# A relational graph network on one core: count units and dense blocks dealt out anew over the items

## The chip, the cores and the metric

One Trainium2 chip, one core. The metric is the device time in microseconds of one launch; the kernel before took 5596.32 us (median of 3 runs, 5590.29 to 5598.12).

## The reference

Three layers over 6,250 nodes of 256 floats and 200,000 edges of 8 relations; destinations are sorted and crowd at the low nodes.

```python
def _rgcn_layer(x, W, root, bias, src, dst, seg):
    agg = jax.ops.segment_sum(x[src], seg, num_segments=N_REL * N_NODES)
    agg = agg.reshape(N_REL, N_NODES, -1)
    return jnp.einsum('rnd,rde->ne', agg, W) + x @ root + bias
...
dst = jnp.minimum((6250 * jax.random.uniform(key, (200000,)) ** 2.0).astype(jnp.int32), 49999)
...
seg = edge_type * N_NODES + dst
h = x
for l in range(N_LAYERS - 1):
    h = jax.nn.relu(_rgcn_layer(h, weights[l], roots[l], biases[l], src, dst, seg))
h = jax.nn.sigmoid(_rgcn_layer(h, weights[-1], roots[-1], biases[-1], src, dst, seg))
...
x = _layernorm(x + h)
```

## The kernel before

The nodes lie in 49 tiles of 128. Tiles 2 to 48 are windows: GpSimd gathers one row of the product table for each edge of a window, 128 rows (a chunk) at a time into 32 slots, and TensorE adds each chunk to the window's sum by a one-hot matmul; four chunks are a quad, which ScalarE names (copies its row numbers) before GpSimd may gather it. Tiles 0 and 1 hold the most edges and are done another way ("kind tile"). In layer 0 they come first, and items beside the windows build a table of counts, in units of two nodes: for every chunk that a unit touches VectorE makes two one-hot tiles and TensorE multiplies them. Two units are a stage, which is written (flushed) to DRAM; `STAGES_OF` says how many stages each item of layer 0 takes. In layers 1 and 2 the counts are read back in blocks of 7 source tiles and multiplied with h, 14 blocks for each of the two tiles, dealt out over the windows' items as `SHARES` says; then the tile is summed in an item of its own. A block comes in two parts, with one buffer each, loaded from ScalarE's queue in the middle of its naming. TensorE also makes the next layer's products in every item of layers 0 and 1.

Of the kernel before, what the change touches and what calls it, by code (L numbers as in the profile page):

```python
# [49 lines left out]
KT = 2  # L50
# [2 lines left out]
BATCH = 2  # L53
STAGE = BATCH * PAIR
STAGES_HELD = 6
STAGES_OF = 6 * (3,) + 12 * (2,) + 22 * (1,)
HOTS = 8
GROUP = 64
BLOCK = 7
NEAR = 4  # L60
SHARES = ((2, 2, 2, 1), (2, 2, 2, 1)) + 2 * (7 * (1,),)
BPLAN = 2
PACK = 11
AHEAD = 4
XNODES = 16
SPARE = 2
XWINDOWS = KT * P // XNODES
# [4 lines left out]
def relational_graph_layers(nc, x, src, dst, edge_type, weights, roots, biases, out):  # L72
# [3 lines left out]
    T = -(-N // P)  # L76
# [16 lines left out]
    STAGES = KT * P // STAGE  # L93
# [2 lines left out]
    BLOCKS = T // BLOCK  # L96
    FAR_T = BLOCK - NEAR
    BUILDS = len(STAGES_OF)
    FRONT = max(STAGES_OF.count(3), sum(len(share) for share in SHARES if 2 in share))
    ROW_X = T + 1  # L100
    PLANS = T + 1 + XWINDOWS + 1
    FIRST_X = T - sum(sum(hosts) for hosts in XHOSTS)
# [60 lines left out]
    with ctx:  # L163
# [293 lines left out]
        @block.sync  # L457
        def _(sp):

            sp.dma_start(xin[:, 0, :], x[0:P, :]).then_inc(x_in[0], 16)  # L460
            for k in range(KD):
                sp.dma_start(w_sb[:, 0, k, :].rearrange("p (r e) -> p r e", e=D),
                             weights[0, :, k * P:(k + 1) * P, :].rearrange("r k e -> k r e")).then_inc(w0_in, 16)
            sp.dma_start(root_sb[:, 0, :, :], roots[0].rearrange("(k p) e -> p k e", p=P)).then_inc(w0_in, 16)

            sp.wait_ge(pads, 1)
            for raw, given in ((src_r, src), (typ_r, edge_type), (dst_r, dst)):
                sp.dma_start(raw[:, 0:FB * P].rearrange("p (b e) -> p b e", e=P),
                             edge_view(given)).then_inc(edges_in, 16)
                sp.dma_start(raw[0:FULL - FB * P, FB * P:(FB + 1) * P],  # L470
                             given[FB * P * P:FULL * P].rearrange("(p e) -> p e", e=P)).then_inc(edges_in, 16)
                sp.dma_start(raw[FULL - FB * P:FULL - FB * P + 1, FB * P:FB * P + E - FULL * P],
                             given[FULL * P:E].rearrange("(p e) -> p e", p=1)).then_inc(edges_in, 16)
            sp.dma_start(bias_all[:, :, :].rearrange("p l e -> p (l e)"),
                         biases.rearrange("l e -> (l e)").partition_broadcast(P)).then_inc(bias_in, 16)

            sp.dma_start(xin[:, 1, :], x[P:2 * P, :]).then_inc(x_in[1], 16)

            def load_x(t, i):
                sp.wait_ge(xt_done, t + i - 1)  # L480
                sp.dma_start(xin[:, i, :], x[ds((t + i) * P, P), :]).then_inc(x_in[i], 16)

            with sp.Fori(2, EARLY - 2, 2) as t:
                for i in range(2):
                    load_x(t, i)

            sp.wait_ge(plan_ready, 1)
            rows = plan[0:1, :].rearrange("a (t k) -> a t k", k=PLAN)
            sp.dma_start(rows[:, ROW_X:PLANS, :], plan_x[0:XWINDOWS + 1, :]).then_inc(plan_in, 16)
            sp.dma_start(rows[:, 0:ROW_X, :], plan_c[0:T + 1, :]).then_inc(plan_in, 16)  # L490
            sp.dma_start(bplan[0:1, :].rearrange("a (u k) -> a u k", k=BPLAN), bplan_c[0:UNITS, :]).then_inc(plan_in, 16)
            load_x(EARLY - 2, 0)
            load_x(EARLY - 2, 1)
            load_x(EARLY, 0)
            for l in range(1, L):
                sp.dma_start(root_sb[:, l, :, :], roots[l].rearrange("(k p) e -> p k e", p=P)).then_inc(late_in, 16)

            def load_weights(l, loaded):
                for k in range(KD):
                    sp.dma_start(w_of(l, k, 0, RD).rearrange("p (r e) -> p r e", e=D),  # L500
                                 weights[l, :, k * P:(k + 1) * P, :].rearrange("r k e -> k r e")).then_inc(loaded, 16)

            for l in range(1, L - 1):
                load_weights(l, late_in)
            sp.wait_ge(plan_in, 48)
            x_total, _, total, _ = totals(sp)

            def tell_arrived(first, end):
                with sp.Fori(first, end, PAIRS) as s:
                    landed = sp.snap(s * (16 // PAIRS) + 16)  # L510
                    for i in range(SLOTS):
                        sp.wait_ge(gathered[i], landed)
                        if i % 2:
                            sp.sem_inc(arrived, 1)  # L514

            after_first = sp.snap(x_total + total)
            tell_arrived(0, after_first)
            sp.wait_ge(flushed, 16 * STAGES_OF.count(3) * 3)
            load_weights(L - 1, last_in)
            tell_arrived(after_first, sp.snap(x_total + total * L))  # L520

# [33 lines left out]
        def _(act):  # L555
# [92 lines left out]
            def next_store(l, s, t):  # L648
                n = (l + 1) * T + s
                r_store(n, t, rtab[(l + 1) % 2])  # L650
                for half in range(2):
                    y_store(n, t, half, ytab[(l + 1) % 2])
# [54 lines left out]
            def item(l, s, t, kind, g, s0):  # L707
                late = after_tile(l, s)
                blocks, after = (), (None,)
                if kind == "dense":  # L710
                    blocks = blocks_at(g, s, s0)
                    after = [lambda: load_block(l, g[0], blocks[0], 1), None]
                    if len(blocks) == 2:
                        after = [after[0], lambda: load_block(l, g[0], blocks[1], 0),
                                 lambda: load_block(l, g[0], blocks[1], 1)]

                def after_one():
                    if late and l == L - 1:
                        last_steps(s - 1, TILE[l][s - 1])
                    if isinstance(s, int) and s == 0:  # L720
                        act.wait_ge(r_stored, 16 * T * (l + 1))
                        if l > 0:
                            act.wait_ge(h_stored, 16 * T * l)
                            act.wait_ge(flushed, 16 * STAGES)
                    load_root(l, s, t)
                    if l < L - 1:
                        if not isinstance(s, int) or s >= 2:
                            h_store(l, s - 2, tile_of(l, s, t, 2))
                        if not isinstance(s, int) or s >= 3:
                            next_store(l, s - 3, tile_of(l, s, t, 3))  # L730
                    if l == 0 and not isinstance(s, int):
                        if kind == "build":
                            flush(t - 2, g)
                    elif l == 0 and s >= 2:
                        of = TILE[0][s - 2]
                        if KT <= of < KT + BUILDS:
                            flush(of, stage_run(of - KT))
                    if kind == "dense" and not late:
                        load_block(l, g[0], blocks[0], 0)
                    if kind == "tile" and l and 2 * g + 2 < GROUPS:  # L740
                        load_block(l, 2 * g + 2, 0, 0)

                if kind == "tile":
                    after_one()
                else:
                    name_rows(l, t, after_one, AHEAD if late else 1, after)
                if l == L - 1 and kind != "tile":
                    last_steps(s, t)

            for l in range(L):  # L750
                walk(act, l, item)
                if l < L - 1:
                    h_store(l, T - 2, TILE[l][T - 2])
                    next_store(l, T - 3, TILE[l][T - 3])
                    h_store(l, T - 1, TILE[l][T - 1])
                    next_store(l, T - 2, TILE[l][T - 2])
                    next_store(l, T - 1, TILE[l][T - 1])
            for s in range(T, T + 3):
                last_steps(s, None)
            act.wait_ge(o_stored, 16 * T)  # L760
# [416 lines left out]
        def _(pe):  # L1177
# [220 lines left out]
            def item(l, s, t, kind, g, s0):  # L1398
# [11 lines left out]
                if kind == "dense":  # L1410
                    blocks = blocks_at(g, s, s0)
                    if isinstance(s, int) and s == s0 and g[1] == 0:
                        open_group(l, g[0])
                    dense_part(l, g[0], blocks[0], 0)
                    dense = [None, lambda: dense_part(l, g[0], blocks[0], 1)]
                    if len(blocks) == 2:
                        dense += [lambda: dense_part(l, g[0], blocks[1], 0), lambda: dense_part(l, g[0], blocks[1], 1)]
                if not isinstance(s, int) or s >= 1:
                    if inner:
                        transpose_h(l, s - 1)  # L1420
# [39 lines left out]
```

## Time and profile before

| | |
|---|---|
| time, median of 3 runs | 5596.32 us |
| time of the profiled execution | 5590.57 us |
| its span | 5588.7 us |
| mean granted TensorE clock | 0.936 of full |
| TensorE busy | 4765.9 us, 85% |
| GpSimd busy | 3927.8 us, 70% |
| VectorE busy | 2163.4 us, 39% |
| gathers, of the product table and of x | 3744 and 320 |

Layer 0's items run from about 635 to 2330 us, layer 1's from there to about 4000, layer 2's to the end. The part ahead of 635 us makes the first products, the plans, and the sums of tiles 0 and 1 for layer 0. A gather counts as about 0.95 us of GpSimd's busy time, and some 0.3 us between two gathers are no busy time, so that GpSimd is at its full rate when it shows 76 of 100 us.

### The profile page before, as it was taken

To read this page: it belongs to the slowest core of one execution; us is meant where nothing else is said; L and a number is where in the kernel's file an instruction comes from. 1 tells how busy PE (TensorE), PEld (TensorE's weight loads), DVE (VectorE), ACT (ScalarE), POOL (GpSimd) and SP (SyncE) were. 2 spreads that over 40 slices of the span, in tenths; PEclk is the share of its full clock that TensorE was granted. 3 is DMA by queue.
4 is the path that set the end of the run, shared out by engine and by line. 5 is a ranking of instruction groups with operands and counts; after the bars stand their busy time and mean duration, and the time that the engine had idled before them with its cause. 6 is when DMAs were issued, how large, how long until landed. Compare 5 with 4: busy or idle time off the path is not lost.

```text
span 5588.7 us, 92875 instructions
## 1 busy us (share of the span) xinstructions
PE 4765.9 (85%) x15886; PEld 2903.8 (52%) x15887; DVE 2163.4 (39%) x4917; ACT 505.4 (9%) x1506; POOL 3927.8 (70%) x4072
## 2 busy tenths in 40 slices
PE   8999988888888899878999999889787988886665
PEld 4555544454555555445565555555454555554443
DVE  5121355655565555322233334344222222233333
ACT  2222100000000000000000000000000111111111
POOL 0665557777777777577777766777577777777776
PEclk9999978999999999999999999999989999998777
DMA  5655434455555565566866775555566766654443
GB/s 176 195 168 166 142 91 151 163 191 168 190 198 179 188 197 189 176 185 184 242 202 207 218 222 156 155 166 172 159 191 180 211 182 185 202 160 117 121 120 106
DMA packets 619577, 974.40 MB, mean 174 GB/s; under 512 B 198081, under 2 KB 443469, under 8 KB 619469
## 3 DMA queue, kind: packets, MB, share of 16 engines
q0 software_dynamic: 195072, 532.94, 32.8%
q10 hardware_dynamic: 410324, 428.61, 23.2%
q1 hardware_dynamic: 14073, 11.58, 0.7%
q8 instruction: 47, 0.77, 0.1%
q14 instruction: 61, 0.50, 0.0%
HBM read 728.76 MB, written 244.03 MB: 174 GB/s over the span
## 4 chain that ended last, share of the span: by engine, by line
PE 40%; POOL 30%; issue 16%; DMA 4%; DVEq 3%; DVE 3%; ACTq 2%; POOLq 1%; ACT 0%; SPq 0%
POOL gath L542 30%; PE bank L1274 18%; PE bank L1204 11%; PE bank L1370 6%; DMA gath<-ytab,rowslot 3%; PE bank L1197 2%; PE bank L1341 1%; PE bank L1389 1%; DVEq L372 1%; DVEq L405 1%; ACTq L372 1%; DVE hot L944 1%; DVEq L1051 1%; DVE key_hot L1053 1%; PE bank L1183 0%
## 5 line engine op out<-in xcount | busy, mean ns | idle before, releaser
L542 POOL DMA_INDIRECT gath<-ytab,rowslot x3744 | 3616.8, 966 | 1291.7 <-issue 1103.9
L1274 PE MATMUL bank<-gath,hot 128*128 x9328 | 2529.7, 419 | 573.6 <-SPq L514 435.1
L1274 PEld LDWEIGHTS bank<-gath,hot 128*128 128x128 f32 x9328 | 1830.6, 206 | 1194.6 <-issue 953.0
L944 DVE SCALAR_TENSOR_TENSOR hot<-node_no,base,dst_t 128x256 f32<-128x256 f32 x2142 | 1019.0, 485 | 1842.0 <-PE bank L1274 1808.9
L1370 PE MATMUL bank<-shared 128*128 128x512 f32 x1568 | 708.6, 604 | 39.8 <-DMA shared<-htab 25.8
L1204 PE MATMUL bank<-w_sb,h_t 128*128 128x512 f32 x1568 | 693.1, 595 | 0.0
L631 ACT COPY rowslot<-rows_t x936 | 180.8, 193 | 4093.4 <-PE bank L1274 3550.4
L542 POOL DMA_INDIRECT gath<-in_x,rowslot x320 | 308.2, 963 | 344.6 <-ACT rowslot L611 251.8
L1370 PEld LDWEIGHTS bank<-shared 128*128 128x128 f32 x1568 | 302.5, 195 | 387.4 <-issue 356.3
L1204 PEld LDWEIGHTS bank<-w_sb,h_t 128*128 128x128 f32 x1568 | 300.3, 191 | 336.2 <-issue 329.7
L1204 PE MATMUL bank<-shared,h_t 128*128 128x512 f32 x784 | 345.1, 593 | 0.0
L1006 DVE TENSOR_TENSOR s_sb<-bank,rin 128x256 f32<-128x256 f32 x147 | 62.4, 425 | 683.0 <-PE bank L1264 356.5
L1341 PE MATMUL bank<-key_hot,low_hot 128*128 x884 | 231.7, 355 | 110.5 <-DVE key_hot L1053 50.8
L1028 DVE COPY ystage<-bank 128x512 f32<-128x512 f32 x392 | 257.3, 684 | 153.0 <-PE bank L1204 152.6
L1204 PEld LDWEIGHTS bank<-shared,h_t 128*128 128x128 f32 x784 | 150.0, 191 | 167.3 <-issue 157.6
L1053 DVE TENSOR_SCALAR key_hot<-iota,unit_key,key_t 128x784 f16 x442 | 220.5, 499 | 0.0
L1341 PEld LDWEIGHTS bank<-key_hot,low_hot 128*128 x884 | 84.1, 97 | 252.1 <-issue 233.3
L944 DVE SCALAR_TENSOR_TENSOR hot<-node_no,base,key_t 128x256 f32<-128x256 f32 x190 | 90.9, 485 | 243.8 <-PE bank L1274 196.2
L1197 PE MATMUL bank<-root_sb,h_t 128*128 128x256 f32 x588 | 169.5, 413 | 10.8 <-DMA root_sb<-in_L_gnn_roots 6.7
L1074 DVE COPY shared<-bank 128x392 f32 (+1 forms) x256 | 132.5, 559 | 10.4 <-issue 9.0
L1051 DVE TENSOR_SCALAR low_hot<-iota,low_t 128x128 f16 x442 | 119.3, 270 | 40.9 <-issue 29.6
L573 ACT COPY ystage<-bank 128x512 f32<-128x512 f32 x196 | 114.5, 585 | 211.3 <-PE bank L1204 210.2
(202 smaller groups left out, 1029.0 us busy)
## 6 DMA issues: line engine op xcount, KB each, us to landing
ytab<-ystage ACTq DMA_DIRECT2D x294, 512.0 KB
gath<-ytab,rowslot POOLq DMA_INDIRECT x3744, 2.8
shared<-atab ACTq DMA_DIRECT2D x56, 1024.0 KB
atab<-shared ACTq DMA_DIRECT2D x64, 784.0 KB
shared<-atab ACTq DMA_DIRECT2D x56, 768.0 KB
shared<-htab ACTq DMA_DIRECT2D x56, 512.0 KB
shared<-htab ACTq DMA_DIRECT2D x56, 384.0 KB
rtab<-rstage ACTq DMA_DIRECT2D x147, 128.0 KB
```

Of the source, the lines that this page charges most:

```text
L542: pool.indirect_dma_start(out=gath[:, i, :], out_offset=None, in_=table, in_offset=bass.IndirectOffsetOnAxis(ap=rowslot[:, i:i + 1], axis= ...
L631: nc.scalar.copy(rowslot[:, ds((g & (PAIRS - 2)) * 2, 4)], rows_t[:, column((chunk + (g - first)) * 2, 4)]).then_inc(rows_ready, 1)
L944: V.scalar_tensor_tensor(hot[:, 2 * j:2 * j + 2, :], node_no[:, :].unsqueeze(1).broadcast_to([P, 2, P]), base[:, ds(row, 1)], given[:, col ...
L1028: V.tensor_copy(ystage[:, k * COLS:(k + 1) * COLS], ps_y[k][:, :]).then_inc(y_taken, 1)
L1051: V.tensor_scalar(flat(low_hot[:, ds(slot, 1), :]), iota_16[:, 0:P], low_t[:, column(c, 1)], None, ALU.is_equal)
L1053: V.tensor_scalar(flat(key_hot[:, ds(slot, 1), :]), iota_16[:, :], unit_key[:, ds(u, 1)], key_t[:, column(c, 1)], ALU.add, ALU.is_equal).t ...
L1074: made = V.tensor_copy(kept[:, :, :, seg:seg + R].rearrange("p a t s -> p (a t) s"), ps_count[d][:, 0:COUNT].rearrange("p (t r) -> p t r", ...
L1197: made = mm(ps_root[i], lhsT=h_t[:, i, k, :], rhs=root_sb[:, l, k, :], start=(k == 0), stop=(k == KD - 1))
L1204: made = mm(ps_y[g][:, :], lhsT=h_t[:, i, k, :], rhs=w_of(l, k, g * COLS, (g + 1) * COLS), start=(k == 0), stop=(k == KD - 1))
L1274: made = mm(acc[:, 0:D], lhsT=hot[:, i, :], rhs=gath_flat[:, ds(of[i], D)], start=False, stop=False)
L1341: made = mm(ps_count[d][:, 0:COUNT], lhsT=flat(low_hot[:, ds(slot, 1), :]), rhs=flat(key_hot[:, ds(slot, 1), d * COUNT:(d + 1) * COUNT]), ...
L1370: made = mm(ps_agg[k][:, :].rearrange("p (g s) -> p g s", s=SEGS), lhsT=blk_h[part][:, i, k * P:(k + 1) * P], rhs=blk_a[part][:, :, i, :], ...
```

## The change

`STAGES_OF` is made of 17 items with two stages (four units) and 30 with one (two units), over all 47 windows of layer 0, where it was 6 items with three, 12 with two, 22 with one, and 7 with none. In layers 1 and 2 the first group's 7 blocks are taken as 4, 3 and no longer as 2, 2, 2, 1, so that the 14 blocks of the first tile stand in six items and no longer in eight, and all that follows comes two windows earlier. After an item of a tile, three quads are named ahead in place of four. The last two flushes of the counts come after layer 0's last stores, and the load of the last layer's weights waits for all flushes. `FRONT`, which sets the least number of quads in the first windows, becomes 6 in place of 8.

```diff
-STAGES_OF = 6 * (3,) + 12 * (2,) + 22 * (1,)
+STAGES_OF = 17 * (2,) + 30 * (1,)
...
-SHARES = ((2, 2, 2, 1), (2, 2, 2, 1)) + 2 * (7 * (1,),)
+SHARES = ((4, 3), (2, 2, 2, 1)) + 2 * (7 * (1,),)
...
-AHEAD = 4
+AHEAD = 3
...
-    FRONT = max(STAGES_OF.count(3), sum(len(share) for share in SHARES if 2 in share))
+    FRONT = max(STAGES_OF.count(3), sum(len(share) for share in SHARES if max(share) > 1))
...
-            sp.wait_ge(flushed, 16 * STAGES_OF.count(3) * 3)
+            sp.wait_ge(flushed, 16 * STAGES)
             load_weights(L - 1, last_in)
...
                     after = [lambda: load_block(l, g[0], blocks[0], 1), None]
-                    if len(blocks) == 2:
-                        after = [after[0], lambda: load_block(l, g[0], blocks[1], 0),
-                                 lambda: load_block(l, g[0], blocks[1], 1)]
+                    if len(blocks) > 1:
+                        after = after[0:1]
+                    for b in blocks[1:]:
+                        after += [lambda b=b: load_block(l, g[0], b, 0), lambda b=b: load_block(l, g[0], b, 1)]
...
+                if l == 0:
+                    for of in TILE[0][T - 2:T]:
+                        if KT <= of < KT + BUILDS:
+                            flush(of, stage_run(of - KT))
...
-                    if len(blocks) == 2:
-                        dense += [lambda: dense_part(l, g[0], blocks[1], 0), lambda: dense_part(l, g[0], blocks[1], 1)]
+                    for b in blocks[1:]:
+                        dense += [lambda b=b: dense_part(l, g[0], b, 0), lambda b=b: dense_part(l, g[0], b, 1)]
```

## Rows read from the trace of the kernel before

**Rows 1.** Busy time by stretch, in layer 0; (x) is the number of instructions.

```profile
core 0: us, PE busy (x) PEld busy (x) DVE busy (x) ACT busy (x) POOL busy (x), PEclk, DMA share, GB/s
...
710.00:770.00 60.00, 48.31 (x157) 26.92 (x157) 32.62 (x88) 1.93 (x10) 35.66 (x37) 0.76 0.26 77
...
1190.00:1250.00 60.00, 50.12 (x194) 30.67 (x193) 36.97 (x92) 2.51 (x13) 45.75 (x47) 0.97 0.57 192
```

**Rows 2.** The same view, in layer 1.

```profile
2300.00:2400.00 100.00, 74.78 (x226) 42.78 (x225) 25.51 (x51) 3.48 (x18) 53.06 (x56) 0.90 0.57 176
2400.00:2500.00 100.00, 78.49 (x243) 49.18 (x242) 22.08 (x47) 3.68 (x19) 75.93 (x80) 0.91 0.65 190
...
2700.00:2800.00 100.00, 99.33 (x317) 57.96 (x316) 25.97 (x53) 3.67 (x19) 75.93 (x80) 1.00 0.79 234
...
3300.00:3400.00 100.00, 99.39 (x330) 59.29 (x328) 38.30 (x77) 3.29 (x17) 61.44 (x65) 1.00 0.57 174
```

**Rows 3.** The page's groups: the block matmuls (L1370) and the count matmuls (L1341).

```profile
L1370 PE MATMUL bank<-shared 128*128 128x512 f32 x1568 | 708.6, 604 | 39.8 <-DMA shared<-htab 25.8
...
L1341 PE MATMUL bank<-key_hot,low_hot 128*128 x884 | 231.7, 355 | 110.5 <-DVE key_hot L1053 50.8
```

## The prediction

> Two engines share the bound. GpSimd's gathers set the pace wherever they run at full rate, 80 in 100 us, 1.25 us each [rows 2]; where TensorE has more to do for a window than that, the slots fill and gathers are lost. What can be won is the lost gathers.
>
> Layer 0. At 710 us only 37 gathers fit in 60 us where 47 fit at 1190 [rows 1]: six units an item, the lowest nodes with the most chunks, with TensorE at a clock of 0.76 and waiting 50.8 us in all for VectorE's one-hots [rows 3]. Taking two of six units out of each of the first six items leaves some 15 fewer chunk visits in the first item and fewer in the next; at about 0.8 us a visit that is 12 us there and some 6 us in the next five. The units come back two an item in the last seven windows, where a visit is little beside the gathers: 3 us lost. The last flushes now lie between the layers, 3 us more. Net 12 us.
>
> Layer 1. TensorE is saturated from 2700 us on (99.33 of 100) and at 3300 only 65 of 80 gathers fit, 19 us lost, with more around the tile items, some 36 us in all by my estimate, while it is idle 25 and 21 us in the first two stretches [rows 2]. A block is 28 matmuls, 708.6 / 56 = 12.7 us [rows 3]. Two more in the first window and one more in the second put 38 us of work into that idle time, of which the layer's start and block loads spoil a third: 24 us less to wait for later.
>
> Layer 2 makes no products, TensorE has room: the new deal gives nothing, and three quads named in place of four may cost 4 us over the tile items.
>
> Sum: 5596 - 12 - 24 + 4 = 5564 us.
>
> The strongest way to slower: four blocks in one window, each part with a single buffer, make ScalarE wait in the middle of its naming for TensorE's block parts, so that gathers starve in the first windows of both layers, 15 us each, and the later flushes hold up layer 1's start: 5610 us.
>
> I predict 5564 us, range 5537 to 5589. Chances: faster 0.84, within 0.2% 0.11, slower 0.05.

## The result, and the profile after

| | before | after |
|---|---|---|
| median of 9 runs | 5595.87 us | 5576.06 us |
| range | 5590.29 to 5601.11 | 5568.29 to 5582.78 |
| ratio, 95% interval | | 0.9965 (0.9955 to 0.9975) |
| profiled execution, its time / its span | 5590.57 / 5588.7 us | 5568.29 / 5566.5 us |
| gathers of the product table | 3744 | 3744 |

The kernel became 19.8 us faster, 0.35%. The profiled execution of after is the fastest of its nine, 8 us under their median. Layer 0 is where profiles differ: in three kernels that deal its count units in the same way it took 1618.0 (this one), 1624.3 and 1627.2 us from its first to its last gather, so that some us of what is read below in layer 0 are spread.

The busy times of after, for the stretches of [rows 1] and [rows 2]; columns as there:

```profile
core 0: us, PE busy (x) PEld busy (x) DVE busy (x) ACT busy (x) POOL busy (x), PEclk, DMA share, GB/s
710.00:770.00 60.00, 48.66 (x173) 30.00 (x172) 33.85 (x88) 2.52 (x13) 41.96 (x43) 0.86 0.36 106
1190.00:1250.00 60.00, 49.60 (x182) 31.73 (x180) 33.88 (x84) 2.32 (x12) 45.96 (x47) 0.91 0.53 176
2300.00:2400.00 100.00, 74.45 (x218) 40.75 (x218) 19.75 (x39) 3.67 (x19) 53.16 (x56) 0.88 0.74 228
2400.00:2500.00 100.00, 92.23 (x282) 54.13 (x282) 20.91 (x44) 3.48 (x18) 76.01 (x79) 0.97 0.75 223
2700.00:2800.00 100.00, 92.79 (x322) 57.87 (x321) 35.69 (x72) 3.87 (x20) 73.47 (x77) 1.00 0.66 199
...
3300.00:3400.00 100.00, 89.13 (x318) 57.98 (x317) 43.02 (x88) 4.46 (x23) 75.52 (x78) 0.98 0.53 160
```

At 710 us 43 gathers fit where 37 did; at 3300 78 where 65 did. But TensorE, now fuller at 2400, is idle again at 2700 (92.79 of 100), where it was saturated before. The page's groups that answer to [rows 3], of after:

```profile
L1375 PE MATMUL bank<-shared 128*128 128x512 f32 x1568 | 711.4, 606 | 49.0 <-DMA shared<-htab 37.7
...
L1346 PE MATMUL bank<-key_hot,low_hot 128*128 x884 | 227.3, 348 | 114.9 <-DVE key_hot L1058 53.9
```

The gathers are the best clock of this kernel, since each layer has exactly 1248 of them. I took the start of each from the trace and set the two kernels against each other:

| start of a gather (us) | before | after | difference |
|---|---|---|---|
| layer 0, no. 1 | 660.6 | 660.1 | -0.5 |
| no. 105 | 825.8 | 807.1 | -18.7 |
| no. 365 | 1175.2 | 1138.3 | -36.9 |
| no. 1093 | 2108.8 | 2066.6 | -42.3 |
| no. 1248, its last | 2306.5 | 2278.1 | -28.4 |
| layer 1, no. 1 | 2337.7 | 2327.4 | -10.3 |
| its last | 3953.3 | 3931.6 | -21.7 |
| layer 2, no. 1 | 3983.8 | 3962.3 | -21.5 |
| its last | 5563.6 | 5542.1 | -21.5 |

So 42 us are won early in layer 0, 14 us are lost over its last seven windows and 18 us in the gap behind its last gather (31.2 us before, 49.3 after), 11 us are won in layer 1, and nothing moves in layer 2. In layer 1, counted from its first gather, the two kernels stand level at its gather 700 (897.6 us before, 897.1 after), and 10 of the 11 us have come by gather 1000, around the second tile.

What the first windows gained can be counted in chunk visits. VectorE makes one key one-hot for each visit. These are the busy times and numbers (x) of its key one-hots alone, in the first window, in the next five, and in the last seven of layer 0, each stretch reaching from VectorE's first step of one item to that of another, before and then after:

```profile
core 0: us, DVE busy (x), PEclk, DMA share, GB/s
678.50:811.60 133.10, 37.43 (x74) 0.77 0.31 93
811.60:1136.40 324.80, 64.72 (x129) 0.90 0.47 156
2175.90:2314.80 138.90, 0.00 (x0) 0.98 0.59 179
```

```profile
677.50:790.30 112.80, 30.29 (x59) 0.82 0.36 106
790.30:1088.80 298.50, 50.27 (x101) 0.90 0.48 154
2143.40:2299.40 156.00, 15.50 (x31) 1.00 0.53 177
```

So 15 visits left the first window and 28 the next five, 43 in all; the six windows became 46.6 us shorter, and the gathers, which run ahead of them in the slots, came 37 us earlier. The last seven windows took on 31 visits.

What the last windows of layer 0 look like. First VectorE's first step of each item, before the change and then after; the bracket is the idle time ahead of it, and its releaser:

```profile
2276.64 0.42 DVE L1006 TENSOR_TENSOR s_sb<-bank,rin 128x256 f32<-128x256 f32 x1 [3.60 <-PE bank L1264]
2298.76 0.42 DVE L1006 TENSOR_TENSOR s_sb<-bank,rin 128x256 f32<-128x256 f32 x1 [5.57 <-PE bank L1264]
```

```profile
2237.66 0.42 DVE L1011 TENSOR_TENSOR s_sb<-bank,rin 128x256 f32<-128x256 f32 x1 [4.99 <-issue]
2260.24 0.42 DVE L1011 TENSOR_TENSOR s_sb<-bank,rin 128x256 f32<-128x256 f32 x1 [4.98 <-issue]
2282.80 0.42 DVE L1011 TENSOR_TENSOR s_sb<-bank,rin 128x256 f32<-128x256 f32 x1 [4.96 <-issue]
2299.41 0.42 DVE L1011 TENSOR_TENSOR s_sb<-bank,rin 128x256 f32<-128x256 f32 x1 [0.59 <-PE bank L1269]
```

Before, VectorE waited for TensorE's last matmul of the window and went on. Now it has nothing to wait for and still starts 5 us late: "issue" is its own register work, the plan and the units' words read ahead of the item's first step; behind the last window, where no item with units follows, it is 0.59 us. The matmul that closes a window's sum, before and after (timeline); the first line of each fence closes window 41, the last line window 48, the last one:

```profile
2174.45 0.17 PE L1264 MATMUL bank<-nought 1*128 1x2 bf16 x1
...
2298.20 0.17 PE L1264 MATMUL bank<-nought 1*128 1x2 bf16 x1
2314.62 0.17 PE L1264 MATMUL bank<-nought 1*128 1x2 bf16 x1
```

```profile
2138.85 0.17 PE L1269 MATMUL bank<-nought 1*128 1x2 bf16 x1
...
2233.06 0.17 PE L1269 MATMUL bank<-nought 1*128 1x2 bf16 x1
2255.64 0.17 PE L1269 MATMUL bank<-nought 1*128 1x2 bf16 x1
...
2299.20 0.17 PE L1269 MATMUL bank<-nought 1*128 1x2 bf16 x1
```

An item with two units takes 22.6 us (2255.64 - 2233.06), but the 16 gathers of most of these windows take 16 x 1.25 = 20 us. TensorE falls behind: the last gather starts 8 us before the last window closes in the kernel before (2306.5 to 2314.6) and 21 us before it now (2278.1 to 2299.2). By the closings, TensorE led by 35.6 us at window 41 (2174.45 - 2138.85) and by 15.4 us at the last (2314.62 - 2299.20): the seven windows took 140.2 us and now take 160.4, 20 us more. From the 42 us by which the gathers led to the 15 us at the last closing, 27 us are gone; the other 7 had been lost by TensorE ahead of these seven windows.

The start of layer 1 in the timelines, before and after: ScalarE's last stores, its first named quad, the first gather.

```profile
2329.16 3.77 ACTq L581 DMA_DIRECT2D ytab<-ystage  x2
2336.72 0.19 ACT L631 COPY rowslot<-rows_t  x1 [49.78 <-issue]
2337.69 0.94 POOL L542 DMA_INDIRECT gath<-ytab,rowslot  x1 [30.28 <-ACT rowslot L631]
```

```profile
2313.74 3.77 ACTq L581 DMA_DIRECT2D ytab<-ystage  x2
2317.60 4.57 ACTq L681 DMA_DIRECT2D atab<-shared  x2
2326.45 0.19 ACT L631 COPY rowslot<-rows_t  x1 [57.34 <-issue]
2327.41 0.94 POOL L542 DMA_INDIRECT gath<-ytab,rowslot  x1 [48.41 <-ACT rowslot L631]
```

From the end of the last store to the first gather it was 4.8 us and is 9.9 us: the last two flushes stand in ScalarE's queue, the second waiting for the first. That is 5 us; 27 + 5 make the 32 us given back.

### The profile page after: what moved, and what is told of

The parts are those of the page before. It is cut to its first block, busy times and chain, and to the rows that moved or that the text cites. A ratio compares the mean times of both kernels' runs of the same rounds, so it can differ in the third digit from the quotient of the medians.

```text
span 5566.5 us, 93412 instructions
## 1 busy us (share of the span) xinstructions
PE 4753.2 (85%) x15886; PEld 2902.0 (52%) x15887; DVE 2160.8 (39%) x4917; ACT 505.3 (9%) x1506; POOL 3919.6 (70%) x4072
## 4 chain that ended last, share of the span: by engine, by line
PE 38%; POOL 31%; issue 17%; DMA 5%; DVE 3%; DVEq 3%; ACTq 2%; POOLq 1%; ACT 0%; SPq 0%
POOL gath L542 31%; PE bank L1279 16%; PE bank L1209 11%; PE bank L1375 7%; DMA gath<-ytab,rowslot 4%; PE bank L1202 2%; PE bank L1346 1%; DVEq L372 1%; PE bank L1394 1%; DVEq L405 1%; ACTq L671 1%; DVE ystage L1033 1%; DVE hot L949 0%; ACTq L372 0%; DMA shared<-htab 0%
```

## The experiments

All are compared with the kernel before, by medians of runs on the same chip: the third and the last with 19 runs of it, 5596.83 us, the others with 18 runs on another chip, 5597.29 us. Against its own runs of the kernel before, the changed kernel's ratio is 0.9965.

### The count units alone

```diff
-SHARES = ((4, 3), (2, 2, 2, 1)) + 2 * (7 * (1,),)
+SHARES = ((2, 2, 2, 1), (2, 2, 2, 1)) + 2 * (7 * (1,),)
-AHEAD = 3
+AHEAD = 4
```

(against the changed kernel)

> The new deal of the count units alone; blocks in eight items and four quads named as before. Theory 1 (the two parts act in stretches of their own): layer 0 as in the changed kernel, 42 us gained by its gather 1092 and 27 + 5 us given back in the last seven windows and between the layers, layer 1 as before; some 10 us under the kernel before, 5586. Rival (the parts lean on each other, or the naming of three quads carries part of the gain): no gain, or 20 us as in the full change.

Measured: 5585.48 us, ratio 0.9979 (0.9969 to 0.9989), 11.8 us faster. In its profile (5593.67 us, 8 us over the median of its runs) the gathers led by 34.0 us at no. 365, by 33.5 at no. 1093, by 22.0 at the last of layer 0 and by 3.5 at the first of layer 1; layer 1 gained nothing (1620.1 us from its first to its last gather, against 1615.6). Theory 1 holds: the units alone give some 12 of the 20 us (the interval of the ratio allows 6 to 17), most of what they win early being given back at the layer's end.

### The blocks alone, with four quads named

```diff
-SHARES = ((2, 2, 2, 1), (2, 2, 2, 1)) + 2 * (7 * (1,),)
+SHARES = ((4, 3), (2, 2, 2, 1)) + 2 * (7 * (1,),)
```

(against the kernel before, with the two places that make a list of more than two blocks and the line of `FRONT`)

> The first tile's 14 blocks in six items alone; counts and naming as before. Theory 1 (a block in a small window costs more TensorE time than its gathers last; the second tile's blocks end two windows earlier, at about 5.5 us each, in layer 1 only): 11 us under the kernel before, 5585; no gain in layer 2. Rival, as the prediction had it (38 us of blocks go into TensorE's idle time in the first windows and come back): 24 us under, 5572. Second rival (four blocks in one window hold up naming): slower.

Measured: 5736.10 us, ratio 1.0246 (1.0228 to 1.0263), 139 us slower, which neither theory had. The reason stands in its page:

```profile
L542 POOL DMA_INDIRECT gath<-ytab,rowslot x3840 | 3709.9, 966 | 1341.5 <-issue 1121.5
```

3840 gathers, not 3744. The window behind a tile gets at least `AHEAD + 2` quads beyond its first. With the second tile two windows earlier that window is no. 22, which has 24 chunks in 6 quads, and with `AHEAD` at 4 is given a seventh. By the inputs' own destinations the layer then has 314 quads where it had 312; 312 x 4 = 1248 is a whole number of rounds of 32 slots, 314 x 4 = 1256 is rounded up to 1280. Each layer pays for 32 more gathers, 40 us, 120 us in all; the gaps between the layers are longer too, 43.1 and 43.8 us in its profile where they were 31.2 and 30.5. The third part of the change, three quads named in place of four, is what keeps the count at 1248.

### The blocks with three quads named

```diff
-AHEAD = 4
+AHEAD = 3
```

(against the kernel of the last experiment)

> The blocks in six items with three quads named, the count units as before. The run with the blocks alone gathered 1280 rows' chunks a layer, not 1248, since with four quads named the window behind the second tile is given a seventh quad, and the round of 32 slots goes over. Theory 1: with three quads it is 1248 again, layer 1 gains some 11 us by two fewer small windows with a block, layers 0 and 2 nothing: 5586. Rival, the prediction's: 24 us in layer 1, 5573. Rival, the padding was not the cause of the 139 us: still over 5700.

Measured: 5589.45 us, ratio 0.9986 (0.9976 to 0.9995), 7.4 us faster, by the interval 3 to 13. It gathers 3744 times again, so the padding was the cause of the 139 us. Layer 1, from its first gather to its last, took 1609.9 us in its profile, against 1615.6 before and 1604.2 in the changed kernel; layer 2 took 1579.8, 1579.7 and 1579.7. Its layer 0, with the old units, took 1652.8 us, 7 more than in the profile of the kernel before, inside the spread that such profiles have here. Theory 1's 11 us is a little high and the prediction's 24 is out. With the units alone, 11.8 + 7.4 = 19.2 us: the two parts add up to the whole change, as well as their intervals can tell.

### The last seven windows of layer 0 count nothing

```diff
-STAGES_OF = 17 * (2,) + 30 * (1,)
+STAGES_OF = 24 * (2,) + 16 * (1,)
```

> The changed kernel with the count units dealt as 24 items of four and 16 of two, so that the last seven windows of layer 0 count nothing and no flush falls between the layers. Theory 1 (two units in a small window make its chain 22.6 us where its 16 gathers need 20): nearly all of the 32 us given back at the end of layer 0 return, less some us for the seven windows that now count four units: 5550, range 5543 to 5560. Rival (the loss at the end comes from earlier deals, or work spread more thinly costs the same anywhere): 5570 or more.

Measured: 5572.84 us, ratio 0.9958 (0.9942 to 0.9975), not to be told from the changed kernel. Half of theory 1 held: the gathers kept their distance over the last windows (-6.1 us at no. 1093, -6.8 at the last), and the gap behind them was 30.9 us again. The other half, that the units would cost only some us elsewhere, fell: the lead went from 34.2 us at no. 625 to 4.3 at no. 885, over the seven windows (19 to 25, gathers 661 to 824) that count four units here and two in the changed kernel. 7 of the 30 us were lost by gather 680, where profiles of one program differ by nearly as much. From these windows, VectorE's first step of two items, each with four units, and gathers that came late because ScalarE named them late:

```profile
1687.49 0.42 DVE L1011 TENSOR_TENSOR s_sb<-bank,rin 128x256 f32<-128x256 f32 x1 [6.48 <-issue]
1721.43 0.42 DVE L1011 TENSOR_TENSOR s_sb<-bank,rin 128x256 f32<-128x256 f32 x1 [6.48 <-issue]
```

```profile
1666.96 0.94 POOL L542 DMA_INDIRECT gath<-ytab,rowslot  x1 [5.45 <-ACT rowslot L631]
1697.09 0.94 POOL L542 DMA_INDIRECT gath<-ytab,rowslot  x1 [4.90 <-ACT rowslot L631]
```

The lead is counted against the kernel before, in which window 19 has four units already: windows 20 to 25 take 12 units and 31 visits more than there (62 key one-hots against 31), and 23 to 30 us were lost over them. At the end 14 units with 31 visits cost 20 to 27 us. A visit comes to between 0.6 and 1.0 us in either place. The windows 20 to 25 had no room left for two more units.

### Every flush written twice

```diff
+                    act.dma_start(atab2[ds((w + k) * P, P), :].rearrange("p (a c) -> p a c", a=1),
+                                  held(act, t, of, k).rearrange("p a t s -> p a (t s)")).then_inc(flushed, 16)
```

(against the changed kernel, with the waits on `flushed` doubled)

> The changed kernel with every stage of counts written twice, the second time to a table that nobody reads. Theory 1 (late windows lose by VectorE's and TensorE's steps for the units, not by the transfers): the last windows' gathers come as in the changed kernel, 3 us more at the layers' boundary where the last two flushes stand in line; 5579. Rival (784 KB more an item in the small windows crowd the gathers and stores): the 27 us lost in the last seven windows about double, 5600.

Measured: 5586.12 us, ratio 0.9980 (0.9970 to 0.9989), 10 us over the changed kernel by medians and 8 by the ratios; that is neither the 5579 of theory 1 nor the 5600 of its rival. From gather no. 1093 to the last the lead shrank by 17.5 us, where it was 13.9, and the gap between the layers was 51.5 us, where it was 49.3; ahead of that its profile was 11 us behind by no. 1093, most of it lost between gathers 620 and 680, a place that moved by some us in another kernel whose layer 0 is the changed kernel's to the letter. Twice the transfers make the 32 us at the end into 38, not 59 or more: the flushes' transfers are a small part of them. Whether the transfers cost something in the earlier windows the runs leave open.

### The third group's blocks in five items

```diff
-SHARES = ((4, 3), (2, 2, 2, 1)) + 2 * (7 * (1,),)
+SHARES = ((4, 3), (2, 2, 2, 1)) + ((2, 2, 1, 1, 1), 7 * (1,))
```

(against the changed kernel, with `FRONT`, the number of first windows that get at least ten quads, kept at 6)

> The changed kernel with the third group's 7 blocks as 2, 2, 1, 1, 1, so that the second tile comes another two windows earlier. Theory 1 (each one-block item in a window of some 25 chunks costs layer 1 about 5 us, and TensorE's idle time now stands behind the first tile, some 20 us): 8 us less in layer 1, nothing in layer 2, 5568. Rival (TensorE's total work up to the second tile sets the end of its backlog, wherever the blocks lie; or windows with two blocks there overrun at once): 5576 or more.

Measured: 5584.39 us, ratio 0.9972 (0.9963 to 0.9982), 8 us over the changed kernel by medians and 4 by the ratios, where 8 under was expected (the intervals of the two ratios overlap). Its profile is 9 us longer in layer 0, which is the same program, so only layer 1 speaks: 1611.4 us against 1604.2. Late gathers of layer 1, in this kernel around the windows with two blocks and then in the changed kernel before its second tile:

```profile
2779.79 0.95 POOL L542 DMA_INDIRECT gath<-ytab,rowslot  x1 [3.14 <-ACT rowslot L631]
2804.66 0.94 POOL L542 DMA_INDIRECT gath<-ytab,rowslot  x1 [4.99 <-ACT rowslot L631]
2848.01 0.95 POOL L542 DMA_INDIRECT gath<-ytab,rowslot  x1 [3.40 <-ACT rowslot L631]
2858.39 0.94 POOL L542 DMA_INDIRECT gath<-ytab,rowslot  x1 [5.69 <-ACT rowslot L631]
```

```profile
3176.67 0.94 POOL L542 DMA_INDIRECT gath<-ytab,rowslot  x1 [3.37 <-ACT rowslot L631]
3210.70 0.94 POOL L542 DMA_INDIRECT gath<-ytab,rowslot  x1 [4.38 <-ACT rowslot L631]
3244.98 0.95 POOL L542 DMA_INDIRECT gath<-ytab,rowslot  x1 [4.50 <-ACT rowslot L631]
3298.69 0.94 POOL L542 DMA_INDIRECT gath<-ytab,rowslot  x1 [8.62 <-ACT rowslot L631]
```

In the second fence 34.0 us pass from one late gather to the next (3176.67 to 3210.70), for 24 gathers of 1.25 us, 30 us: the 4 us that a window with one block costs there. The rival held. The two windows that took a second block overran at once, and layer 1 lost there more than it saved at the second tile: counted from its first gather it was 20 us behind the changed kernel by its gather 700 (916.6 us against 897.1) and 7 at its last.

## Why the prediction was right in its direction and its range, and wrong in three of its terms

The kernel was forecast at 5564 us, range 5537 to 5589, and took 5576.06, 19.8 us under the kernel before where 32 were forecast. The main cause: taking two of six count units out of each of the first six windows of layer 0 took 43 chunk visits out of them and let the gathers run 33 to 37 us ahead within some 400 of them; of the lead that layer 0's gathers reached, 34 to 42 us, 30 to 32 us were given back at the end of the layer, most of it in its last seven windows, which had counted nothing before; and ending the second tile's blocks two windows earlier gave layer 1 7 to 11 us. With the new deal of the units alone the kernel took 5585.48 us against 5597.29; with the new deal of the blocks and three quads named, and the old units, 5589.45 against 5596.83; 11.8 + 7.4 us are the whole.

- What bounds the kernel. The forecast said that GpSimd's gathers set the pace at 1.25 us each, and that only lost gathers can be won. Right: the gathers of a layer start 1.25 us apart wherever nothing holds them up, each layer has 1248 gathers in both kernels, layer 2, which loses none, took 1579.7 us from first to last gather in both, and the gain can be read from the gathers' starts alone.
- Layer 0's early gain was forecast at 18 us: 15 fewer chunk visits in the first window at 0.8 us each, 12 us, and some 6 us in the next five. It measured 37 us by gather 365, and 42 by gather 1093 in one profile, 34 and 33.5 in another with the same units. The price of a visit was near, the number of visits was not. The first window went from 74 to 59 visits, the 15 that were forecast, but the next five went from 129 to 101: 28 fewer, which at 0.8 us are 22 us and not 6. 37 us for 43 visits are 0.86 us a visit. What a unit costs beside its visits (words read into registers, a first and a last step on TensorE, copies that TensorE's next unit waits for) was not measured apart, as units and visits went out together; in the first window the granted clock rose as well, from 0.77 to 0.82.
- The late windows' cost was forecast at 3 us, since a visit there is "little beside the gathers". Between the gathers' lead of 42 us and the closing of the last window, 15 us earlier than before, 27 us were lost, 20 of them in the last seven windows themselves, which took 140.2 us and now take 160.4. They took on 31 visits, and the forecast's own 0.8 us a visit would have made that 25 us. The gathers did not hide them: an item with two units there takes 22.6 us, its 16 gathers 20 us, so TensorE, and the naming behind it, falls further back with each. VectorE starts each such item 5 us late by reading registers, where it is 0.6 us without units behind it; how much of the loss is this start alone was not tried.
- That layer 0's net came out as forecast is luck. 12 us were forecast, and it was 10 us in the profile and 11.8 us by medians with the units alone, because the gain was 24 us larger than its term (42 against 18) and the loss 26 us larger (32 against 6).
- That the price lies in the windows that are too small, not in the end of the layer, was shown by dealing the units as 24 items of four and 16 of two, so that the last seven windows count nothing. The 32 us at the end came back, and 30 us were lost around windows 20 to 25, which then carried four units where the kernel before has two, 31 visits more; the kernel took 5572.84 us, as good as the change itself (ratios to the kernel before 0.9958 and 0.9965, intervals overlapping). Nor is it the writing: with every stage of counts written twice the loss at the end went from 32 to 38 us.
- The flushes between the layers were forecast at 3 us and cost 5: 4.8 us passed from the last store to the next gather, and 9.9 us now, with two flushes of 784 KB in ScalarE's queue between them.
- Layer 1 was forecast at 24 us, from 38 us of block work moved into TensorE's idle time in the first windows. The step that failed is the overlap: work put into TensorE's idle time does not come back later. It measured 11 us in the profile of the change, and the whole deal 7.4 us by medians when made alone (3 to 13 by its interval). The work did go where it was sent (TensorE busy 92 of 100 us at 2400 where it was 78), but the idle time came back behind the first tile, where each window again has a single block (93 of 100 at 2700, once 99). TensorE's idle time cannot be saved up: the gathers run at most 32 slots ahead. Counted from layer 1's first gather, nothing is won by its gather 700 (897.6 us before, 897.1 after) and 10 us by gather 1000. That is where the second tile stands, and what is won there is that two fewer small windows carry a block, where an item took 34 us and its 24 gathers 30. A further try, the third group's blocks as 2, 2, 1, 1, 1, made layer 1 7 us longer (1611.4 against 1604.2): the windows with two blocks overran at once.
- Layer 2 was forecast to gain nothing from the blocks, which held, and to lose 4 us over three quads named in place of four, which it did not (1579.7 us in both). The forecast took this part for a small cost and missed what it is for. With the blocks moved and four quads still named, the window behind the second tile is padded with a seventh quad, the rounds of 32 slots go over from 1248 to 1280 gathers a layer, and the kernel took 5736.10 us; with three, and the count units still as before, it took 5589.45.
- The feared way to slower, ScalarE held up by single-buffered blocks in the middle of its naming, did not show: at 2400 to 2500 us, with four and three blocks in the first windows, 79 gathers fit in 100 us, against 80 before.

## What to carry to other kernels

Side work that is dealt over the items of a pipeline has to be counted item by item, where it is taken out and where it is put in, and set against the slack of each item; the average slack of the stretch and the work's busy time say little. Here one price, 0.8 us a chunk visit, with the visits counted in every window, would have given 34 us of gain and 25 us of loss where 37 and 27 were measured. Moving such work away from full items pays only when it lands where the item's own bound still leaves room, and a slack that is not used in its window is gone once the buffers are full. And count the unit of the bounding engine (here the gathers) in every variant first: a seventh quad in one window cost 139 us through the rounding, more than anything that the change was about.

## What the runs showed of the hardware that I had not expected

Reading one word of a plan from SBUF into a register takes VectorE's sequencer 0.31 us, and the two steps that take the word apart another 0.18 us each, in the changed kernel's line that reads a unit's word:

```profile
L405 DVEq FUSED_REGOPS  x244: 53/183/190, 674.1 to 2282.2; - x122
L405 DVEq TENSOR_LOAD <-bplan x128: 297/308/322, 673.7 to 2281.8; - x128
```

0.31 + 2 x 0.18 = 0.67 us a unit lies near what the items show: VectorE began 4.98 us late with two units and 6.48 us late with four, 0.75 us a unit. The Trainium skill, page "DMA: Bandwidth & Descriptors", section "Latency and other measured facts", gives a floor of about 600 ns for a `tensor_load`. The trace does not agree for this kind, a load from SBUF at 297 to 322 ns, and the measurement decides.

The same program also spread by as much as the parts of the change are worth: nine runs of the changed kernel lay between 5568.29 and 5582.78 us, and layer 0 with the same deal of units took 1618.0, 1624.3 and 1627.2 us in three profiles (the first and the third of the same program there, the second with four quads named ahead of its first window in place of three), part of it at the last windows with four units (gathers 620 to 730). Why it varies there was not tried.
